# Value heads centred once in the weights and the loaded state, bonus and head sums added in PSUM, new call order

**Profiler page.** The page is one execution under the profiler, slowest core; times in us unless marked ns, Lnnn a source line. Parts: engine busy times, 40 slices in busy tenths (PEclk is TensorE's granted clock), DMA queues, the critical chain, the costliest instruction groups (busy, mean ns, idle before and its releaser), DMA issues.

```text
span 128.9 us, 2471 instructions; the slowest of 8 cores (127.1 to 128.9 us)
## 1 busy us (share of the span) xinstructions
PE 114.6 (89%) x898; PEld 72.5 (56%) x898; DVE 98.8 (77%) x197; ACT 78.7 (61%) x201; POOL 49.1 (38%) x52
## 2 busy tenths in 40 slices
PE   6949999999999999899999998999848499799990
PEld 5726534454666476668756665764215227487880
DVE  0033598798599881889649899999999994999953
ACT  0309956636787889966864835792055605957890
POOL 8011799500000000195190069999999200000000
PEclk9999999999999999999999999999999959999999
DMA  4899996000000000000000000000000000000013
GB/s 132 192 260 322 401 291 270 15 5 0 3 0 8 0 0 5 0 0 5 0 0 0 0 0 0 3 5 0 0 3 0 3 0 0 5 0 0 0 41 122
DMA packets 3484, 6.73 MB, mean 52 GB/s; under 512 B 1040, under 2 KB 1936, under 8 KB 3216
## 3 DMA queue, kind: packets, MB, share of 16 engines
q1 hardware_dynamic: 2880, 6.17, 14.6%
q10 hardware_dynamic: 592, 0.41, 1.3%
HBM read 6.05 MB, written 0.52 MB: 51 GB/s over the span
## 4 chain that ended last, share of the span: by engine, by line
PE 48%; DVE 33%; issue 6%; DMA 5%; ACT 4%; SPq 1%; DVEq 0%
PE bank L275 42%; DVE wide L738 11%; DMA w_sb<-w 5%; DVE wide L729 5%; PE bank L340 5%; DVE mid L706 3%; DVE stat L637 3%; DVE x L660 2%; DVE mid L665 1%; DVE mid L776 1%; DVE mid L789 1%; ACT wide L861 1%; DVE mid L794 1%; DVE stat L639 1%; DVE mid L654 1%
## 5 line engine op out<-in xcount | busy, mean ns | idle before, releaser
L275 PE MATMUL bank<-mid,w_sb 128*128 128x256 f32 (+3 forms) x160 | 27.7, 355 | 1.4 <-ACT mid L930 0.9
L275 PEld LDWEIGHTS bank<-mid,w_sb 128*128 128x128 f32 (+2 forms) x160 | 21.5, 183 | 7.1 <-issue 2.5
L1140 POOL TENSOR_TENSOR mid<-mid,xn 128x512 f32<-128x512 f32 x8 | 10.5, 1316 | 37.5 <-DVE mid L706 37.2
L738 DVE TENSOR_TENSOR_SCAN wide<-bank,wide 128x512 f32<-128x512 f32 x16 | 18.6, 1204 | 0.3
L1129 POOL TENSOR_TENSOR wide<-small,wide 128x1024 f32<-128x1024 f32 x7 | 16.3, 2353 | 0.0
L275 PE MATMUL bank<-wide 128*64 128x512 f32 x64 | 16.1, 610 | 0.0
L275 PE MATMUL bank<-w_sb,mid 128*128 128x256 f32 x48 | 12.2, 398 | 2.0 <-DVE mid L758 1.9
L275 PE MATMUL bank<-small,cst 32*128 32x512 f32 (+1 forms) x40 | 12.2, 589 | 1.7 <-DVE wide L729 1.4
L861 ACT COPY wide<-bank 128x512 f32<-128x512 f32 x16 | 9.2, 583 | 5.9 <-PE bank L340 5.8
L614 DVE TENSOR_REDUCE mx<-bank 128x8 f32<-128x512 f32 x16 | 11.0, 685 | 1.8 <-PE bank L275 1.6
L618 DVE TENSOR_TENSOR wide<-bank,mx 128x512 f32<-128x512 f32 x16 | 11.1, 691 | 1.1
(11 more groups left out here) (102 smaller groups left out, 194.0 us busy)
## 6 DMA issues: line engine op xcount, KB each, us to landing
w_sb<-w SPq DMA_DIRECT2D x1, 1536.0 KB, 13.7
w_sb<-w SPq DMA_DIRECT2D x1, 1120.0 KB, 10.8
small<-cT SPq DMA_DIRECT2D x2, 256.0 KB, 5.3
small<-xT SPq DMA_DIRECT2D x2, 256.0 KB, 7.0
w_sb<-w SPq DMA_DIRECT2D x2, 256.0 KB, 8.1
xb<-xtok SPq DMA_DIRECT2D x2, 256.0 KB, 9.5
out<-mid SPq DMA_DIRECT2D x4, 128.0 KB, 1.7
rowv_sb<-rowv SPq DMA_DIRECT2D x1, 384.0 KB, 8.4
```

The source lines that it names most:

```text
L275: return nc.tensor.matmul(out, lhsT, rhs, start=start, stop=stop, skip_group_check=True)
L738: v.tensor_tensor_scan(column(T[i]["a"], j), T[i]["bank"][0][:, :], column(T[i]["a"], j), 0.0, ALU.mult, ALU.add).then_inc(S["s"], 1)
L1140: g.tensor_tensor(seqs(T[i]["mix"][n]), seqs(T[i]["mix"][n]), now(T[i]["xn1"][:, :]), ALU.add)\
```

**Old kernel.**

- time, median of 3 (lowest to highest): 130.35 us (130.16 to 131.35)
- the profiled execution: its own time; span of its slowest core: 130.75 us; 128.9 us
- spans of the 8 cores: 127.1 to 128.9 us
- TensorE (PE) busy: 114.6 us (89%)
- VectorE (DVE) busy: 98.8 us (77%)
- ScalarE (ACT) busy: 78.7 us (61%)
- GpSimd (POOL) busy: 49.1 us (38%)
- chain that ended last: PE 48%, DVE 33%, issue 6%, DMA 5%, ACT 4%

**Reference program.**

```python
v = (x5[:, :, 2] @ Wv.T).reshape(b, l, H, S)
s0 = state[:, (2 + S) * i + 2:(2 + S) * (i + 1)].reshape(b, H, S, S)
def step(s, rkvw):
    r_t, k_t, v_t, w_t = rkvw
    a = k_t[:, :, :, None] * v_t[:, :, None, :]
    out = jnp.einsum('bhk,bhkd->bhd', r_t, u * a + s)
    return (a + w_t[:, :, :, None] * s, out)
_, outs = jax.lax.scan(step, s0, xs)
a4 = att.reshape(b, l, H, S)
m = jnp.mean(a4, axis=-1, keepdims=True)
var = jnp.mean((a4 - m) ** 2, axis=-1, keepdims=True)
att = ((a4 - m) * jax.lax.rsqrt(var + EPS)).reshape(b, l, E) * gn_w + gn_b
x = x + att * g @ Wo.T
# then layer norm, token shift, rr = sigmoid(xr @ Wr.T), kk = relu(xk @ Wk.T)^2, x + rr * (kk @ Wv.T)
```

**Change tried.** The columns of `wvv` are now centred over each head once, by four matmuls with `center8` and a copy back to the weights (`wvv` is loaded untransposed for that), and the head mean is taken off the loaded state with small GpSimd operations (`meanf`, `restf`). `attf`, `centerb` and `centerg` are gone. VectorE writes the bonus back to its PSUM bank, `acc` adds the head sums onto it there, and `squareg` and `xhgf` read that bank. The order of the calls is new on every engine.

```diff
+            def centerw(i):
+                pe.wait_ge(S["w1a_in"], 16)
+                pe.wait_ge(S["cst2_in"], 16)
+                pe.wait_ge(S["q_ev2"], 4)
+                for c in range(2):
+                    for h in range(2):
+                        last = mm(T[1]["bank"][3][:, c * E + h * P:c * E + (h + 1) * P], Wc("wvv", h, c * P), C["center8"])
+                last.then_inc(S["wc_mm"], 1)
...
             def v1mm(i):
+                pe.wait_ge(S["wc"], 1)
...
-                    last = mm(two(T[i]["bank"][1][:, :])[:, c, :], s8u[:, c * P:(c + 1) * P], half(T[i]["rk1"], c))
+                    last = mm(two(T[i]["bank"][1][:, :])[:, c, :], s8u[:, c * P:(c + 1) * P], half(T[i]["rk1"], c),
+                              c == 0, True)
...
-                              T[i]["a"][:, n * CM:(n + 1) * CM], q == 0, q == 1)
+                              T[i]["a"][:, n * CM:(n + 1) * CM], False, q == 1)
...
-            def centerb(i, m):
-                pe.wait_ge(S["bonus"], i + 1)
-                pe.wait_ge(S["a"], PAIRS * (i + 1))
-                mm(of_bank(T[i], 3, m), C["center8"], of_tile(T[i]["bonus"], m), True, False)
-            def centerg(i, m):
-                pe.wait_ge(S["att"], 2 * i + m + 1)
-                mm(of_bank(T[i], 3, m), C["center8"], tile(T[i]["att"], m), False, True).then_inc(S["cen_mm"], 1)
...
-                mm(of_bank(T[i], 1, m), C["mean8"], tile(T[i]["sq2"], m)).then_inc(S["varg_mm"], 1)
+                mm(of_bank(T[i], 3, m), C["mean8"], tile(T[i]["sq2"], m)).then_inc(S["varg_mm"], 1)
...
-                v.tensor_tensor(T[i]["bonus"], T[i]["bank"][1][:, :], T[i]["v1"], ALU.mult).then_inc(S["bonus"], 1)
+                v.tensor_tensor(T[i]["bank"][1][:, :], T[i]["bank"][1][:, :], T[i]["v1"], ALU.mult).then_inc(S["bonus"], 1)
...
             def xhgf(i, m):
-                dve.wait_ge(S["sqg"], 2 * i + m + 1)
+                dve.wait_ge(S["sqg"], 2 * i + 2)
-                v.tensor_tensor(two(tile(T[i]["xhg"], m)), two(of_bank(T[i], 3, m)), of_tile(T[i]["gg"], m), ALU.mult)\
+                v.tensor_tensor(two(tile(T[i]["xhg"], m)), of_tile(T[i]["bank"][1][:, :], m), of_tile(T[i]["gg"], m), ALU.mult)\
...
+            def wcf(i):
+                act.wait_ge(S["wc_mm"], 1)
+                s.copy(W["wvv"], T[1]["bank"][3][:, :]).then_inc(S["wc"], 1)
...
-            def attf(i, m):
+            def squareg(i, m):
                 act.wait_ge(S["acc_mm"], 2 * (i + 1))
-                s.copy(two(tile(T[i]["att"], m)), of_tile(T[i]["bank"][1][:, :], m)).then_inc(S["att"], 1)
-            def squareg(i, m):
-                act.wait_ge(S["cen_mm"], 2 * i + m + 1)
-                s.activation(tile(T[i]["sq2"], m), of_bank(T[i], 3, m), ACT.Square).then_inc(S["sqg"], 1)
+                s.activation(two(tile(T[i]["sq2"], m)), of_tile(T[i]["bank"][1][:, :], m), ACT.Square).then_inc(S["sqg"], 1)
...
# VectorE, from the last scans to the first projection
-            scan(1, 1); outer(1, 2); gatep(1); scan(1, 2); outer(1, 3); ggate(1); scan(1, 3); xhgf(0, 0)
-            gate(0, 0); bonusf(1); receive(1, 3); xhgf(0, 1); res2(0, 0); gate(0, 1); spread2(0, 0)
+            gatep(1); outer(1, 2); scan(1, 2); xhgf(0, 0); ggate(1); outer(1, 3); gate(0, 0); scan(1, 3)
+            res2(0, 0); bonusf(1); receive(1, 3); spread2(0, 0); xhgf(0, 1); normal2(0, 0); gate(0, 1)
...
# TensorE, attention stage
-            tr(0, 1, 0); pv(0, 0); tr(0, 1, 1); qk(0, 3, 0); qk(0, 3, 1); qk(1, 0, 0); qk(1, 0, 1); tr(0, 2, 0)
+            tr(0, 1, 0); centerw(0); tr(0, 1, 1); qk(0, 3, 0); qk(0, 3, 1); qk(1, 0, 0); tr(0, 2, 0); pv(0, 1)
...
# GpSimd
+            e0f(1); meanf(1); restf(1); row2f(0); row2f(1); rk1f(0); add_x(0, 4); receivep(0, 0); add_x(1, 1)
...
-          "wvv": rows(L1["Wv"].T[:, v_order]), "wg": rows(L1["Wg"].T[:, v_order]), "woo": rows(L1["Wo"].T[v_order]), "fr": rows(L1["ffn_Wr"].T),
+          "wvv": rows(L1["Wv"][v_order]), "wg": rows(L1["Wg"].T[:, v_order]), "woo": rows(L1["Wo"].T[v_order]), "fr": rows(L1["ffn_Wr"].T),
```

More of the change, by code:

```diff
@@ L53 @@
     "wk_in", "vec_in", "wq_in", "cst_in", "wo_in", "cst2_in", "w1a_in", "w1b_in", "rows_in", "bqs", "ready", "eyes",
-    "zeros", "warm", "xb", "w1f", "w1g", "s8u",
+    "zeros", "warm", "xb", "w1f", "w1g", "s8u", "wc_mm", "wc", "s0",
     "k_mm", "k_ev", "kbd", "kbdg", "q_mm", "q_ev", "q_ev2", "v_mm", "v_ev",
@@ L61 @@
     "e", "w", "v1_mm", "v1", "k1_mm", "k1", "r1_mm", "r1", "g_mm", "ge", "ge1", "grc", "gg",
-    "vrep_mm", "rk1", "ruk_mm", "bonus", "rest", "a", "s", "rs", "rsp", "acc_mm", "att", "cen_mm", "sqg", "varg_mm", "rstdg",
+    "vrep_mm", "rk1", "ruk_mm", "bonus", "rest", "a", "s", "rs", "rsp", "acc_mm", "sqg", "varg_mm", "rstdg",
     "xhg", "ggb", "ggw", "yg0", "yg",
@@ L112, in xattn_rwkv @@
         s8u = sb("s8u", 2 * P)
-        eps = sb("eps", 2)
+        eps = sb("eps", 3)
         ones = sb("ones", 1)
@@ L137, in xattn_rwkv @@
                           [("c", CM), ("x", CM), ("kT", TOK), ("vbd", NB * KV // 2 * VP), ("rcp", P), ("oT", CM)],
-                          [("v1", CM), ("k1", CM), ("r1", CM), ("gg", CM), ("bonus", CM), ("rk1", CM)])
+                          [("v1", CM), ("k1", CM), ("r1", CM), ("gg", CM), ("rk1", CM)])
             mid = arena(f"mid{i}",
@@ L142, in xattn_rwkv @@
                          ("xxx", TOK), ("xxg", L), ("xgd", TOK), ("dec", P), ("decd", TOK)] + [(f"mix{n}", CM) for n in range(5)],
-                        [("sq2", CM), ("lnv2", CM), ("rstd2", CM), ("att", CM), ("xhg", CM), ("ggb", CM), ("x2", CM),
+                        [("sq2", CM), ("lnv2", CM), ("rstd2", CM), ("xhg", CM), ("ggb", CM), ("x2", CM),
                          ("xh2", CM), ("rr", CM), ("krelu", CM), ("res", CM), ("sx2", CM), ("xk", CM), ("xr", CM)])
@@ L153, in xattn_rwkv @@
             t["restr"] = sb(f"restr{i}", REST)
+            t["s0m"] = sb(f"s0m{i}", 4 * HS)
             t["prob"] = [t["prob0"], t["prob1"]]
@@ L348, in pv @@
                 pe.wait_ge(S["pt_ev"], 8 * i + 2 * b + 2)
+                if i == 1 and b == 0:
+                    pe.wait_ge(S["wc"], 1)
                 if b > 0:
@@ L523, in tr2 @@
                 pe.wait_ge(S["xh2"], 2 * i + m + 1)
+                pe.wait_ge(S["xhg"], 2 * i + 2)
                 for c in range(2):
@@ L559, in warm @@
                 pe.wait_ge(S["zeros"], 1)
-            warm(0, 5); v_proj(0); k_proj(0); q_proj(0); k_proj(1); q_proj(1); qk(0, 0, 0); qk(0, 0, 1)
-            v_proj(1); qk(0, 1, 0); tr(0, 0, 0); qk(0, 1, 1); tr(0, 0, 1); qk(0, 2, 0); qk(0, 2, 1)
-            tr(0, 1, 0); pv(0, 0); tr(0, 1, 1); qk(0, 3, 0); qk(0, 3, 1); qk(1, 0, 0); qk(1, 0, 1); tr(0, 2, 0)
-            pv(0, 1); tr(0, 2, 1); qk(1, 1, 0); qk(1, 1, 1); tr(0, 3, 0); pv(0, 2); tr(0, 3, 1); tr(1, 0, 0)
-            qk(1, 2, 0); pv(0, 3); qk(1, 2, 1); tr(1, 0, 1); wo(0, 0); wo(0, 1); tr(1, 1, 0); qk(1, 3, 0)
@@ L566, in _ @@
-            tr(1, 1, 1); pv(1, 0); tr(1, 2, 0); qk(1, 3, 1); tr1(0, 0); tr(1, 2, 1); tr1(0, 1); pv(1, 1)
-            w1mm(0); tr(1, 3, 0); pv(1, 2); tr(1, 3, 1); w2mm(0, 0); w2mm(0, 1); w2mm(0, 2); w2mm(0, 3)
-            pv(1, 3); w2mm(0, 4); wo(1, 0); dec1(0); wo(1, 1); v1mm(0); k1mm(0); r1mm(0); tr1(1, 0); tr1(1, 1)
-            dec2(0); vrep(0, 0); w1mm(1); vrep(0, 1); gmm(0); w2mm(1, 0); w2mm(1, 1); vrep(0, 2); w2mm(1, 2)
-            w2mm(1, 3); w2mm(1, 4); v1mm(1); vrep(0, 3); dec1(1); k1mm(1); r1mm(1); dec2(1); vrep(1, 0)
@@ L571, in _ @@
[L571 to L575, removed]
@@ L576, in _ @@
-            fvmm(0, 1); fvmm(1, 0); fvmm(1, 1)
+            warm(0, 5); k_proj(0); v_proj(0); q_proj(0); k_proj(1); q_proj(1); qk(0, 0, 0); qk(0, 0, 1)
+            v_proj(1); qk(0, 1, 0); tr(0, 0, 0); qk(0, 1, 1); tr(0, 0, 1); qk(0, 2, 0); qk(0, 2, 1); pv(0, 0)
+            tr(0, 1, 0); centerw(0); tr(0, 1, 1); qk(0, 3, 0); qk(0, 3, 1); qk(1, 0, 0); tr(0, 2, 0); pv(0, 1)
+            tr(0, 2, 1); qk(1, 0, 1); qk(1, 1, 0); tr(0, 3, 0); pv(0, 2); tr(0, 3, 1); tr(1, 0, 0); qk(1, 1, 1)
+            qk(1, 2, 0); pv(0, 3); qk(1, 2, 1); tr(1, 0, 1); wo(0, 0); wo(0, 1); tr(1, 1, 0); pv(1, 0)
@@ new lines, in _ @@
+            tr(1, 1, 1); qk(1, 3, 0); tr(1, 2, 0); qk(1, 3, 1); tr1(0, 0); tr1(0, 1); pv(1, 1); tr(1, 2, 1)
+            w1mm(0); tr(1, 3, 0); pv(1, 2); tr(1, 3, 1); w2mm(0, 0); w2mm(0, 1); w2mm(0, 2); w2mm(0, 3)
+            pv(1, 3); w2mm(0, 4); wo(1, 0); wo(1, 1); dec1(0); v1mm(0); k1mm(0); r1mm(0); tr1(1, 0); dec2(0)
+            tr1(1, 1); vrep(0, 0); w1mm(1); vrep(0, 1); gmm(0); w2mm(1, 0); w2mm(1, 1); w2mm(1, 2); vrep(0, 2)
+            w2mm(1, 3); w2mm(1, 4); v1mm(1); vrep(0, 3); dec1(1); k1mm(1); dec2(1); r1mm(1); rukmm(0)
@@ L578, in _ @@
+            vrep(1, 0); gmm(1); vrep(1, 1); acc(0, 0); acc(0, 1); vrep(1, 2); varg(0, 0); vrep(1, 3); rukmm(1)
+            wo1(0, 0); varg(0, 1); acc(1, 0); acc(1, 1); tr2(0, 0); varg(1, 0); wo1(0, 1); varg(1, 1)
+            fkmm(0, 0); wo1(1, 0); wo1(1, 1); tr2(0, 1); fvmm(0, 0); frmm(0, 0); tr2(1, 0); tr2(1, 1)
```

(102 more changed lines are left out.)

3 lines of the change are left out of this document (removed).

**Effect.** Change in run time: -0.5%.

Over 20 runs of each, the changed kernel took 130.17 us (median) and the kernel before 130.91 us. The ratio is 0.995, with a 95% interval of 0.993 to 0.997: a gain of 0.5%, some 0.65 us, where 1.95 us were forecast. What changed more is the spread: the kernel before lies between 129.82 and 131.37 us, the changed one between 129.70 and 130.39 us.

The account below looks back on a forecast made before the run. Bounds: VectorE from 76 to 102.4 us, TensorE to 109 us, then latency. Sum: 130.35 - 1.9 - 1.0 + 1.06 = 128.5 us, put at 128.4 for GpSimd's earlier multiplication; range 126.7 to 130.3 us.

Parts of the forecast that it names:

- 0.1 us as a gain for moving GpSimd's first such multiplication ahead: New order puts GpSimd's first multiplication by r ahead of its full stretch (23.77 of 26.40 us); forecast 128.4 instead of 128.5.
- from 109 us to the end no engine is full, so latency counts: Tail from 109 us: TensorE and VectorE each busy 15.7 of 19.9 us, so removed latency was taken to shorten the kernel.
- the 1.9 us of copy, centring matmul and square: Between group 1's head sums and their square, 107.08 to 108.97 us: step removed, square starts where the copy did, 1.9 us saved.
- The 1.0 us for the early projection of group 0: Group 0's gate ahead of the last scans: its projection leaves the crowded TensorE stretch (102.4 to 109 us), an estimated 1.0 us saved.
- The 1.06 us for centring the weights: Attention stage, TensorE full (31.36 of 31.40 us): four added 128x128 matmuls, counted whole as a cost of 1.06 us.
- the mean clock of 0.74 from 102.4 to 109 us: Stretch where TensorE was read as busy throughout, at a mean granted clock of 0.74.
- The way to the slower side that was named: Full TensorE attention stage waits on copy or late weights, 2.5 us more, tail unshortened: 131.9 us; slower by over 1%: chance 0.08.

**Why the prediction was wrong.**

The kernel was forecast 1.95 us faster (128.4 us); it became 0.5% faster, about 0.65 us, with the time of 130.17 us just inside the forecast range, whose upper end was 130.3 us. That it lies inside is luck, for the gain that there is has another source than those forecast.

- The main cause of the outcome: the forecast saving was to come from shorter waits behind the scans, and VectorE had few waits to lose. From its first scan (67 us) to its last operation it waited 2.3 of 57.8 us, and only 0.6 us of that between the scans and the channel mix. On six of eight cores that stretch took 57.8 us before and 57.8 to 57.9 us after. What was measured as a gain is the clock: on the two other cores of the profiled run the granted clock had fallen to its lower level over group 1's sums, and the stretch took 59.3 us. Six dummy matmuls that held the clock at 1.0 in the kernel before, with its sums and its order as they were, gave the same ratio (0.9949) as the whole change (0.995).
- What little the change did save, its own order took back. VectorE's waits in the stretch fell from 2.3 to 1.6 us (0.36 of that is a wait that a longer operation now covers), and its busy time rose from 54.5 to 55.3 us. A VectorE subtraction takes 1.74 us instead of 0.68 and the first product of group 0's gate 0.78 instead of 0.42, both while GpSimd multiplies states by r. The forecast had counted 0.1 us as a gain for moving GpSimd's first such multiplication ahead; that multiplication is the one beside the subtraction. By these rows the two overlaps cost about 1.1 us (an estimate: 1.06 and 0.36 us, less a wait of 0.36 us that VectorE had behind the subtraction before). That this much would come back without them is not shown: no run took the overlaps away.
- The step that failed: "from 109 us to the end no engine is full, so latency counts", by which the 1.9 us of copy, centring matmul and square were counted whole. VectorE's 15.7 us busy out of 19.9 us was an average over two parts. Up to about 117 us its list is nearly back to back, and the idle time lies behind that, where TensorE's last 6.5 us are back to back. The 1.9 us are real as a duration, on a core with the clock at its upper level there too (105.26 to 107.16 us on core 0). The step itself did vanish, and the square starts 0.7 us earlier against the first scan than with the old sums and the clock kept (39.2 us against 39.9), but of VectorE's wait there only 0.3 us went.
- The 1.0 us for the early projection of group 0 failed in the same way. The gate's 1.2 us of VectorE work (0.40 and twice 0.42) moved from behind the last scans to ahead of them, and took 1.6 us there (0.40, 0.78 and 0.42).
- The 1.06 us for centring the weights was right as a duration and wrong as a cost: without it the changed kernel took 0.9955 of the kernel before, as with it, since in the new order it fills a wait of 0.77 us of TensorE. In the old order, where TensorE has no such wait, the transposes behind it start 0.9 us later.
- The prediction read the mean clock of 0.74 from 102.4 to 109 us, but no term of its sum asks what the change does to the clock. In these kernels less TensorE work between the scans gave longer slow stretches. With the new sums in the old order the kernel took 134.6 us, 3.2% more than before, with mean clocks of 0.62 to 0.70 from 90 to 110 us; where dummy matmuls held the clock it took 131.7 to 131.9 us. So the new sums need the new order: it keeps the slow stretch under VectorE's scans, where holding the clock gains nothing (ratio 0.9937 with dummies, 0.995 without).
- The Trainium skill (TensorE: Matmul & The Clock Gate, "What's actually happening") says that the throttled level is the default and that activity releases it. The runs here agree: the same list with eleven dummy matmuls between 94 and 102 us showed 1.00 where it had shown 0.54.
- The way to the slower side that was named, a wait in the attention stage for the copy or the weights, was seen nowhere in the changed kernel; the way that the runs did show, the clock, was not named.
- The Trainium skill (Perfetto Trace Analysis, "Optimization Strategy") says that the most-contended engine can change from one part of a kernel to the next. The trace agrees: TensorE leads over the whole span (89% against 77%), and VectorE with 26.10 of 26.40 us between 76 and 102.4 us.

Two things are left open. With the new sums in the old order at full clock, first scan to end is 0.9 us longer than before; VectorE's waits there are 3.4 us instead of 2.3, and the wait of 1.05 us for the second square is all of the difference, but no run took that wait away alone. And no run has the new order with GpSimd's multiplications kept off VectorE's subtraction and gate, so how much faster the changed kernel could be is an estimate.

**What to carry to other kernels.**

Before pricing a latency that a change removes, walk down the list of the other busy engine (here VectorE) through that very stretch and add up its waits: this sum (0.6 us here) bounds the gain from shorter waits, whatever the chain of waits shows, for the chain names who came last and not by how little. Afterwards compare how long the same operations take: a new order can put two engines beside each other and lengthen an operation that nobody changed (0.68 to 1.74 us here). Do it on every core: if two cores of eight run another length, find out what they have, since the slowest sets the time. Work taken from TensorE can slow what is left of it, so look where its clock falls afterwards, and place the slow stretch where another engine has the work.

**What the hardware showed that was not expected.**

- A VectorE operation that began during a GpSimd multiplication could wait for it. The subtraction of 128x512 took 0.68 us alone and 1.74 us beside the multiplication, ending 0.55 us after it. The outer product just ahead of it, which reads a PSUM bank, kept its 1.20 us beside the same multiplication. In the kernel before, where a VectorE addition of the same size began first (73.97 us), it kept its 0.68 us, and the GpSimd addition beside it took 1.56 us instead of 1.18.
- The granted clock fell although TensorE was never idle for long: in the kernel with the new sums in the old order TensorE was busy for 4.65 of 5 us, then waited 1.83 us for VectorE, and in the 5 us from 90 us on, which hold most of that wait and 3.51 us of work, the mean clock was 0.62.
- In the kernel before, the fall came at another time on each core, and on cores 5 and 7 not at all (mean clock 1.000). From one execution of this same program to the next, one core shows 0.987 and then 1.000, so which matmuls run slow is not fixed by the program alone.
- Useless matmuls can pay: six of 128x256 in idle time took 0.5% off the kernel before, and their cost in the chain was not measurable (first scan to end 57.8 us on every core).
